# Delta rule: the scaled key products leave PSUM by ScalarE and VectorE instead of ScalarE alone, with a reordered walk

**Trace summary.** The page is one execution under the profiler, slowest core; times in us unless marked ns, Lnnn a source line. Parts: engine busy times, 40 slices in busy tenths (PEclk is TensorE's granted clock), DMA queues, the critical chain, the costliest instruction groups (busy, mean ns, idle before and its releaser), DMA issues.

```text
span 1013.2 us, 22026 instructions
## 1 busy us (share of the span) xinstructions
PE 940.2 (93%) x7958; PEld 601.1 (59%) x7958; DVE 731.4 (72%) x2866; ACT 653.3 (64%) x1531; POOL 334.9 (33%) x720
## 2 busy tenths in 40 slices
...
DMA packets 77692, 45.44 MB, mean 45 GB/s; under 512 B 53008, under 2 KB 68880, under 8 KB 77328
## 3 DMA queue, kind: packets, MB, share of 16 engines
...
## 4 chain that ended last, share of the span: by engine, by line
PE 69%; DVE 16%; ACT 7%; DMA 2%; POOL 2%; issue 2%; SPq 1%; ACTq 0%; POOLq 0%; DVEq 0%
PE psum L1102 7%; PE psum L995 7%; PE psum L921 6%; PE psum L559 6%; PE psum L1092 3%; PE psum L860 3%; PE psum L832 3%; PE psum L834 3%; DVE pool L1583 3%; PE psum L1086 3%; PE psum L1088 3%; DVE sol_t L1588 3%; PE psum L568 2%; ACT pool L1818 2%; ACT pool L2023 2%
## 5 line engine op out<-in xcount | busy, mean ns | idle before, releaser
L1804 ACT ACTIVATE pool<-psum 128x512 f32<-128x512 f32 x144 | 83.3, 596 | 58.1 <-PE psum L921 27.9
L1818 ACT ACTIVATE pool<-pool,small 128x128 f32<-128x128 f32 x224 | 91.6, 484 | 38.3 <-POOL small L2185 38.1
L559 PE MATMUL psum<-sb_const,pool 128*128 128x128 f32 x672 | 99.1, 282 | 9.6 <-ACT pool L1818 2.8
L921 PE MATMUL psum<-pool,firw 128*32 128x512 f32 (+7 forms) x960 | 106.4, 578 | 0.1
L2180 POOL TENSOR_SCALAR small<-small 128x4 f32<-128x4 f32 x88 | 22.2, 252 | 249.9 <-DVE small L1174 247.8
L559 PEld LDWEIGHTS psum<-sb_const,pool 128*128 128x128 f32 x672 | 78.3, 145 | 38.3 <-issue 19.0
L2183 POOL TENSOR_TENSOR small<-small,minus_half 128x4 f32<-128x4 f32 x88 | 92.3, 1049 | 7.3
L995 PE MATMUL psum<-pool,sb_l1a 128*128 128x512 f32 x192 | 92.1, 632 | 2.1 <-ACT pool L1804 2.1
L1102 PEld LDWEIGHTS psum<-sb_l1f,pool 128*128 128x128 f32 x640 | 78.3, 192 | 15.6 <-issue 13.9
L1102 PE MATMUL psum<-sb_l1f,pool 128*128 128x128 f32 x640 | 83.5, 278 | 0.0
L1405 DVE TENSOR_TENSOR pool<-pool,psum 128x512 f32<-128x512 f32 x80 | 52.7, 681 | 38.7 <-ACT pool L2090 16.6
...
## 6 DMA issues: line engine op xcount, KB each, us to landing
...
```

Source lines behind the costliest of these rows:

```text
L559: m = e.transpose(f.ap[:, part(b)], src[:, part(b)], ident)
L921: m = e.matmul(b4(f.ap)[32 * c:32 * c + 32, :, 4 * kg:], firw[:, col, :], vsh[:, c, :, 0:P - 4 * kg], start=n == 0, stop=n == len(kgs) - 1)
L1804: e.activation(slot(g, i), f.ap, ACT.Copy).then_inc(f.emptied, 1)
L1818: m = e.activation(dst[:, part(b)], src[:, part(b)], ACT.Identity, bias=v["nm"][:, b:b + 1], scale=v["r"][:, b:b + 1])
```

**Old kernel.**

| | before |
|---|---|
| time, median of 3 | 1013.28 us (1011.01 to 1014.31) |
| the profiled execution: its own time, its span | 1015.0 us, 1013.2 us |
| TensorE matmul busy | 940.2 us (93%) |
| VectorE busy | 731.4 us (72%) |
| ScalarE busy | 653.3 us (64%) |
| GpSimd busy | 334.9 us (33%) |
| mean granted clock of TensorE | 0.958 |

**Computes.**

```python
q = _l2norm(q)
k = _l2norm(k)
v = v * beta[..., None]
kb = k * beta[..., None]
...
A = jnp.einsum('bhncd,bhned->bhnce', kbc, kc)
eye = jnp.eye(chunk, dtype=q.dtype)
T = eye + jnp.tril(A, -1)
inv = jax.scipy.linalg.solve_triangular(T, jnp.broadcast_to(eye, T.shape), lower=True, unit_diagonal=True)
u = inv @ vc
w = inv @ kbc
```

**Patch.** Heads 0 and 1 stay with ScalarE, one operation a batch. Heads 2 and 3 go to VectorE, one operation of 128x512 a head, with the factor broadcast over the tokens. The store of the diagonal blocks waits for both engines. The walk (ORDER) is replaced by another order of the same steps.

```diff
@@ ORDER: all lines replaced; the stretch of groups 0 and 1 around b_kk
-b_ez/1 f_lt/3 c_w1/7 f_hid.0-1/3 c_ft/7 f_gw/2 b_fir.0/1 f_e.0-5/2 f_d.0-2/2 b_ag/0 b_q2/1 b_ks/1 b_sol/0 f_mu/3
...
+f_tr/3 c_hF/7 c_ft/6 b_vs/1 b_q/1 f_lg/3 f_gl/2 c_fa/6 b_qs/1 b_fir.3/0 b_sh/1 b_ez/1 b_kk/0 f_lt/3 c_w1/7 f_gw/2
+f_hid.0-1/3 f_e.0/2 b_ks/1 b_k2/1 f_e.1-4/2 b_fir.0/1 c_ft/7 f_d.0/2 b_ag/0 f_hid.5/2 b_sol/0 b_x.0/0 f_e.5/2
...
         def b_ag(g, k):
-            f = fill("b_kk", g, "h3")
-            o.wait_ge(f.emptied, f.n)
+            for h in (1, 3):
+                f = fill("b_kk", g, f"h{h}")
+                o.wait_ge(f.emptied, f.n)
...
+        def b_kk(g, k):
+            o.settle()
+            for h in range(NH // 2, NH):
+                f = full("b_kk", g, f"h{h}")
+                e.tensor_tensor(b4(slot(g, 8 + h)), b4(f.ap), rep(small[g]["gg"][:, h, :], P), ALU.mult).then_inc(f.emptied, 1)
...
         def b_kk(g, k):
             gg = small[g]["gg"]
             o.wait_ge(sem("beta_made"), g + 1)
-            for h in range(NH):
+            for h in range(NH // 2):
                 f = full("b_kk", g, f"h{h}")
                 for b in range(GB):
                     m = e.activation(slot(g, 8 + h)[:, part(b)], f.ap[:, part(b)], ACT.Copy, scale=gg[:, h, b:b + 1])
```

More of the change, by code:

```diff
@@ L38 @@
 ORDER = """
[L39 to L53, removed]
@@ L54 @@
-b_vT/0 b_gg/0 b_fir.2/0 c_pT/7 f_na/1 c_hF/6 f_lt/2 f_mu/2 f_hid.0-2/2 c_pv/7 c_nb/3 f_hid.3/2 b_tr/1 f_tr/3 c_w1/6
-b_v/1 f_hid.4-5/2 c_na/7 c_ft/6 b_vs/1 b_sh/1 f_cnt/2 b_q/1 b_k/1 f_gl/2 c_fa/6 b_qs/1 f_lg/3 c_hF/7 b_fir.3/0 b_kk/0
-b_ez/1 f_lt/3 c_w1/7 f_hid.0-1/3 c_ft/7 f_gw/2 b_fir.0/1 f_e.0-5/2 f_d.0-2/2 b_ag/0 b_q2/1 b_ks/1 b_sol/0 f_mu/3
-b_x.0-2/0 f_d.3-4/2 b_k2/1 b_vT/1 f_d.5/2 c_nb/6 b_x.3/0 f_out/2 b_x.4/0 f_cnt/3 b_x.5-6/0 c_fa/7 f_gl/3 b_x.7-10/0
-f_na/2 b_ss/1 b_fir.1/1 f_hid.2/3 b_x.11-12/0 f_hid.3/3 b_x.13-14/0 b_tr/2 b_fir.2/1 b_k/2 b_x.15/0 f_hid.4/3 b_x.16/0
@@ L59 @@
[L59 to L93, removed]
@@ L94 @@
-f_e.0-2/4 f_mu/5 g_d.0/3 g_h.3/3 g_na/1 g_na/2 f_e.3-4/4 f_d.0/4 f_e.5/4 f_lg/6 g_d.1/3 g_h.4/3 g_d.2/3 f_d.1-2/4
-g_lg/3 g_wd/3 g_h.5/3 f_cnt/5 f_lt/6 f_gl/5 f_mu/6 g_b3.0-1/3 f_hid.2/7 f_hid.1-2/5 g_d.3/3 g_h.6/3 f_d.3-5/4 f_cnt/6
-f_out/4 g_b4/3 f_gl/6 f_gw/5 g_e0/3 g_d.4/3 f_hid.3/7 f_na/4 g_d.5/3 g_e1/3 g_b5/3 f_e.0/5 f_hid.3/5 f_e.1-3/5 b_tr/4
-f_gw/6 f_hid.4/7 f_e.0-1/6 b_k/4 g_out/1 b_v/4 b_vs/4 f_hid.4/5 f_e.4/5 b_q/4 f_e.2/6 g_out/2 f_d.0-1/5 g_b6/3 g_d.6/3
-f_d.2-4/5 b_qs/4 f_hid.5/5 f_e.3-4/6 f_d.0/6 f_e.5/5 f_d.1/6 b_q2/4 b_ks/4 b_k2/4 f_e.5/6 f_lg/7 f_d.5/5 f_lt/7 b_sh/4
@@ L99 @@
-b_ez/4 f_mu/7 g_h.7-9/3 b_fir.0-1/4 f_d.2-4/6 b_ss/4 f_out/5 g_d.7/3 f_cnt/7 f_na/5 b_qn/4 g_d.8-9/3 f_gl/7 f_d.5/6
-f_out/6 b_tr/5 g_b7/3 b_q/5 b_v/5 b_vT/4 b_qs/5 b_q2/5 b_gg/4 g_e2/3 g_e3/3 g_st/3 b_k/5 b_fir.2/4 f_gw/7 f_na/6
-b_fir.3/4 b_tr/6 f_e.0-4/7 b_ks/5 b_k2/5 b_vs/5 b_sh/5 f_hid.5/7 b_q/6 b_kk/4 f_e.5/7 f_d.0/7 b_ag/4 b_sol/4 b_k/6
-f_d.1/7 b_ez/5 f_d.2-5/7 f_out/7 b_v/6 b_x.0-1/4 b_ss/5 b_x.2-3/4 b_fir.0/5 b_x.4/4 b_qs/6 b_q2/6 b_x.5-6/4 b_ks/6
-b_k2/6 b_vs/6 b_sh/6 b_ez/6 g_na/3 g_out/3 b_x.7-12/4 f_na/7 b_qn/5 b_x.13-15/4 b_fir.1/5 b_x.16-17/4 b_vT/5
@@ L104 @@
-b_x.18-22/4 b_gg/5 b_x.23-39/4 b_fir.2-3/5 b_kk/5 b_x.40-41/4 b_ag/5 b_sol/5 b_x.42/4 b_fir.0/6 b_x.43-51/4 b_fir.1/6
-b_ss/6 b_x.52-61/4 b_xo/4 b_tr/7 b_rs/4 b_vT/6 b_fir.2/6 b_k/7 b_x.0/5 b_v/7 b_vs/7 b_x.1-4/5 b_qn/6 b_xt/4 b_ks/7
-b_x.5-8/5 b_gg/6 b_rl/4 b_sh/7 b_ez/7 b_x.9-13/5 b_q/7 b_x.14/5 b_k2/7 b_fir.3/6 b_kk/6 b_u.0/4 b_vT/7 b_x.15-19/5
-b_qs/7 b_x.20-22/5 b_p.0/4 b_x.23-26/5 b_q2/7 b_u.1/4 b_x.27-28/5 b_ss/7 b_x.29-31/5 b_fir.0/7 b_x.32-41/5 b_qn/7
-b_x.42-44/5 b_p.1/4 b_ag/6 b_sol/6 b_x.45-46/5 b_gg/7 b_x.0/6 b_x.47-48/5 b_x.1/6 b_x.49-50/5 b_x.2/6 b_x.51/5 b_x.3/6
@@ L109 @@
-b_x.52/5 b_x.4/6 b_x.53/5 b_x.5/6 b_x.54/5 b_x.6/6 b_x.55/5 b_fir.1-2/7 b_x.7/6 b_x.56/5 b_x.8-9/6 b_x.57/5
-b_x.10-12/6 b_x.58/5 b_x.13/6 b_x.59/5 b_x.14-16/6 b_fir.3/7 b_x.60/5 b_x.17/6 b_x.61/5 b_x.18-19/6 b_xo/5 b_x.20-24/6
-b_u.2/4 b_x.25-29/6 b_kk/7 b_x.30-32/6 b_rs/5 b_x.33/6 b_p.2/4 b_at/4 b_x.34-35/6 b_u.3/4 b_x.36-37/6 b_us/4 b_xt/5
-b_x.38-40/6 b_rl/5 b_u.0/5 b_x.41-48/6 b_o/4 b_x.49-50/6 b_p.0/5 b_oT/4 b_x.51/6 b_ag/7 b_x.52/6 b_sol/7 b_u.1/5
-b_x.53/6 b_x.0/7 b_x.54/6 b_x.1-5/7 b_x.55/6 b_x.6-8/7 b_x.56/6 b_x.9/7 b_x.57/6 b_x.10/7 b_x.58/6 b_x.11-14/7
@@ L114 @@
-b_x.59/6 b_x.15-17/7 b_x.60/6 b_x.18/7 b_oF/4 b_x.61/6 b_x.19-21/7 b_p.1/5 b_x.22-28/7 b_r.0/4 b_u.2/5 b_x.29/7 b_xo/6
-b_x.30/7 b_p.2/5 b_x.31-33/7 b_at/5 b_x.34-36/7 b_u.3/5 b_rs/6 b_r.1/4 b_x.37-38/7 b_us/5 b_xt/6 b_x.39-40/7 b_rl/6
-b_x.41-43/7 b_u.0/6 b_o/5 b_x.44-47/7 b_p.0/6 b_x.48-49/7 b_lg/4 b_x.50/7 b_u.1/6 b_x.51/7 b_oT/5 b_x.52-53/7 b_p.1/6
-b_x.54/7 b_lt/4 b_x.55-58/7 b_w/4 b_x.59-60/7 b_oF/5 b_x.61/7 b_u.2/6 b_mx.0-1/4 b_xo/7 b_rs/7 b_mx.2-3/4 b_ac/4
-b_xt/7 b_rl/7 b_r.0/5 b_p.2/6 b_ms/4 b_at/6 b_r.1/5 b_u.0/7 b_u.3/6 b_on/4 b_us/6 b_lg/5 b_lt/5 b_p.0/7 b_w/5 b_nF/4
@@ L119 @@
-b_o/6 b_u.1/7 b_wo/4 b_oT/6 b_p.1/7 y_v/4 y_k/4 b_u.2/7 b_mx.0-2/5 b_p.2/7 b_na/4 b_oF/6 b_mx.3/5 y_tr/4 b_at/7
-b_u.3/7 y_q/4 b_ac/5 b_ms/5 b_r.0/6 y_sc/4 y_ex/4 b_r.1/6 b_us/7 b_o/7 y_pT/4 b_lg/6 b_on/5 b_nF/5 b_oT/7 b_lt/6
-y_pv/4 b_w/6 b_oF/7 b_mx.0-3/6 y_na/4 b_r.0/7 b_ac/6 g_tr/4 b_ms/6 b_wo/5 b_r.1/7 g_h.0-1/4 b_na/5 b_on/6 y_k/5 y_k/6
-g_b0/4 g_lg/4 b_nF/6 y_tr/5 b_lg/7 g_h.2/4 b_wo/6 y_q/5 g_b1/4 g_d.0/4 g_h.3/4 y_v/5 b_lt/7 b_w/7 g_d.1/4 g_b2/4
-b_na/6 y_v/6 y_sc/5 b_mx.0/7 g_wd/4 b_mx.1-2/7 y_ex/5 g_h.4/4 g_d.2-3/4 g_e0/4 b_mx.3/7 y_tr/6 g_b3.0-1/4 y_q/6 b_ac/7
@@ L124 @@
-b_ms/7 g_h.5/4 y_pT/5 y_sc/6 g_b4/4 y_ex/6 y_pv/5 g_d.4-5/4 g_h.6-7/4 y_na/5 g_h.8/4 g_d.6/4 b_on/7 b_nF/7 y_k/7
-g_tr/5 g_h.9/4 y_pT/6 b_wo/7 g_h.0-1/5 g_b0/5 y_pv/6 g_d.0/5 b_na/7 y_tr/7 g_h.2/5 g_d.1/5 y_q/7 g_h.3/5 y_na/6
-g_d.2/5 g_h.4-5/5 g_b5/4 g_d.3/5 g_lg/5 g_wd/5 y_v/7 y_sc/7 g_tr/6 g_e1/4 y_ex/7 g_h.6/5 g_d.7-8/4 g_b6/4 g_b0/6
-g_d.4/5 g_b1/5 y_pT/7 g_e0/5 g_h.7/5 g_d.5/5 g_h.8/5 y_pv/7 g_d.9/4 g_b7/4 g_b1/6 g_b2/5 g_b2/6 g_h.0/6 g_b3.0/5
-g_b3.0/6 g_e2/4 g_e3/4 g_st/4 g_b3.1/5 g_b3.1/6 g_lg/6 g_d.0/6 y_na/7 g_b4/5 g_na/4 g_tr/7 g_e1/5 g_h.1-2/6 g_b5/5
@@ L129 @@
-g_b0/7 g_b4/6 g_b1/7 g_lg/7 g_h.0-1/7 g_b2/7 g_h.3/6 g_b6/5 g_d.0/7 g_b5/6 g_b3.0-1/7 g_b4/7 g_wd/6 g_wd/7 g_h.2-3/7
-g_d.1/7 g_d.1/6 g_d.2/7 g_b5/7 g_h.4/7 g_b6/6 g_b6/7 g_d.3/7 g_h.4/6 g_d.2-3/6 g_h.5-6/7 g_h.5-6/6 g_b7/5 g_d.4/6
-g_d.4/7 g_d.6-7/5 g_b7/6 g_e2/5 g_e2/6 g_h.9/5 g_h.7/6 g_h.7/7 g_d.5/6 g_h.8/6 g_d.6-7/6 g_h.9/6 g_e0/6 g_e1/6 g_d.5/7
-g_e0/7 g_d.8-9/5 g_e3/5 g_b7/7 g_d.8-9/6 g_st/5 g_d.6/7 g_h.8-9/7 g_e1/7 g_out/4 g_d.7/7 g_e3/6 g_st/6 g_na/5 g_na/6
-g_e2/7 g_d.8-9/7 g_e3/7 g_st/7 g_na/7 g_out/5 g_out/6 g_out/7
+a_y/0 a_y/1 a_load/0 s_a a_ga/0 a_ga/1 a_s0/0 a_km/0 a_km/1 a_kt/0 a_s0/1 a_err/0 a_kt/1 a_dots/0 a_y/2 a_y/3 a_err/1
@@ new lines @@
+a_s0/2 a_dots/1 c_v/0 a_c/0 a_s0/3 a_ga/2 a_ga/3 s_m s_x a_y/6 a_s1/0 c_v/1 a_out/0 c_v/2 a_km/2 a_km/3 c_v/3 a_kt/2
+a_c/1 a_s0/6 a_y/7 a_kt/3 a_err/2 a_err/3 a_s1/1 a_dots/2 a_na/0 s_f s_b1 a_out/1 a_dots/3 a_ga/6 x_tr/0 a_s0/7 x_v/0
+a_ga/7 a_c/2 x_q/0 a_km/6 a_km/7 a_na/1 c_v/6 x_sc/0 a_s1/2 x_tr/1 s_b2 x_q/1 x_ex/0 a_out/2 x_sc/1 a_c/3 x_v/1 x_pT/0
+x_ex/1 x_pv/0 a_na/2 x_pT/1 s_y s_g1 a_kt/6 x_na/0 x_pv/1 a_s1/3 x_hF/0 x_tr/2 a_err/6 a_dots/6 x_na/1 c_q/0 a_kt/7
+x_q/2 c_sc/0 c_ex/0 x_hF/1 x_sc/2 a_err/7 a_out/3 c_pT/0 x_ex/2 c_pv/0 a_dots/7 c_q/1 s_g2 a_na/3 x_v/2 c_sc/1 c_na/0
@@ new lines @@
+x_tr/3 x_pT/2 a_c/6 c_hF/0 c_w1/0 c_ex/1 a_s1/6 x_pv/2 c_ft/0 a_c/7 x_q/3 c_pT/1 x_sc/3 x_na/2 c_fa/0 a_s1/7 x_hF/2
+x_ex/3 c_nb/0 a_out/6 a_out/7 c_pv/1 c_q/2 s_g3 c_v/7 x_pT/3 f_tr/0 x_v/3 a_na/6 a_na/7 c_sc/2 f_lg/0 x_pv/3 c_ex/2
+x_tr/6 x_tr/7 f_lt/0 f_mu/0 c_na/1 f_hid.0-1/0 x_na/3 f_hid.2-4/0 c_hF/1 x_hF/3 f_cnt/0 f_hid.5/0 f_gl/0 x_q/6 x_q/7
+c_q/3 x_sc/6 c_pT/2 c_w1/1 x_sc/7 x_ex/6 c_sc/3 f_gw/0 c_ft/1 c_pv/2 c_ex/3 f_e.0-1/0 x_v/6 f_e.2-4/0 c_fa/1 c_pT/3
+c_na/2 s_g4 x_ex/7 x_v/7 f_d.0-1/0 c_pv/3 f_d.2/0 c_nb/1 f_e.5/0 x_pT/6 f_d.3-5/0 f_tr/1 f_out/0 x_pv/6 c_na/3 f_lg/1
@@ new lines @@
+x_pT/7 f_lt/1 f_na/0 x_pv/7 f_mu/1 c_hF/2 x_na/6 b_tr/0 f_hid.0-1/1 b_q/0 c_w1/2 x_hF/6 c_hF/3 f_hid.2/1 f_cnt/1
+b_qs/0 b_q2/0 b_v/0 c_w1/3 a_load/1 x_na/7 b_k/0 f_gl/1 c_ft/2 c_q/6 x_hF/7 f_hid.3-5/1 f_gw/1 b_vs/0 c_q/7 f_e.0-2/1
+c_sc/6 c_fa/2 b_ks/0 b_k2/0 c_sc/7 c_ex/6 b_sh/0 b_ez/0 f_e.3-4/1 c_nb/2 c_ft/3 f_d.0/1 b_ss/0 f_e.5/1 f_d.1-3/1
+c_pT/6 c_ex/7 f_d.4-5/1 f_out/1 c_pv/6 b_qn/0 c_fa/3 b_vT/0 f_tr/2 b_fir.0-1/0 b_gg/0 f_na/1 f_lg/2 b_fir.2/0 c_na/6
+f_lt/2 b_tr/1 f_mu/2 f_hid.0-1/2 c_pT/7 f_hid.2/2 c_pv/7 b_k/1 c_hF/6 b_v/1 c_nb/3 c_w1/6 c_na/7 f_cnt/2 f_hid.3-4/2
@@ new lines @@
+f_tr/3 c_hF/7 c_ft/6 b_vs/1 b_q/1 f_lg/3 f_gl/2 c_fa/6 b_qs/1 b_fir.3/0 b_sh/1 b_ez/1 b_kk/0 f_lt/3 c_w1/7 f_gw/2
+f_hid.0-1/3 f_e.0/2 b_ks/1 b_k2/1 f_e.1-4/2 b_fir.0/1 c_ft/7 f_d.0/2 b_ag/0 f_hid.5/2 b_sol/0 b_x.0/0 f_e.5/2
+b_x.1-2/0 f_d.1-4/2 f_mu/3 f_d.5/2 f_out/2 b_x.3/0 c_fa/7 f_hid.2/3 b_x.4/0 f_hid.3/3 b_q2/1 b_x.5/0 f_hid.4/3 b_x.6/0
```

(17 more changed lines are left out.)

61 lines of the change are left out of this document (60 added, 1 removed).

**Forecast.** In the second layer's delta rule it took VectorE as nearly full, TensorE not the limit everywhere. 8.5 us off less 5.5 us added gave 3 us faster; with the reordering's slight lean to a gain, 1009 us, range 996 to 1021.

**After the run.** New time over old: 0.9951, so close to no change.

The changed kernel took 1007.35 us (median of 4, 1006.91 to 1009.33) beside 1013.48 us before (median of 4): ratio 0.9951, 95% interval 0.9927 to 0.9975, so 6.1 us faster. In a second set of runs it took 1007.50 us beside 1013.32 us: ratio 0.9943 (0.9915 to 0.997). The ratios are formed from the runs themselves and differ by up to 0.2% from the quotient of the medians that stand beside them.

The account below looks back on a forecast made before the run.

Parts of the forecast that it names:

- The copies' 4.25 us: Second layer's delta rule: ScalarE's sixteen copies delay the solve in four of eight groups; eight copies offer 8.5 us.
- VectorE's products: Second layer's delta rule: two added 684 ns operations a group, 11 us in all, delaying solves by 5.5 us at most.
- ScalarE's relief: Fewer scaled copies in the second layer's delta rule relieve ScalarE of 17 us, mostly off the path.
- The walk is worth some 6 us either way: Reordering throughout, groups 0 to 7, priced by no row: some 6 us either way, slight lean to a gain.
- The way to the slower side: Both delta-rule stages: VectorE's in-order queue stalls solves, TensorE starves and loses clock; near 1019 us, chance of slower 0.28.

**Why the prediction was right in the time and wrong in the reasons.**

The forecast was 1009 us (996 to 1021), faster; 1007.35 us was measured. The sum behind it was not what happened, and that 1009 lies so near to 1007.35 is luck.

**The main cause.** Neither half of the change gains by itself: the new walk alone took 1.003 of the time before (1.0003 to 1.0058), the split alone 1.0034 (1.0013 to 1.0055), both together 0.9951 and, in a second set of runs, 0.9943. So they gain only together. The new walk is 5 to 6 us ahead at 244 us in every kernel that has it. What it needs the split for is read from the profiles. In the second delta-rule stage it lays the work of the three engines so that VectorE has little else to do while ScalarE makes its copies: with sixteen copies of 4.23 us in a row, short ScalarE operations that TensorE or VectorE wait for stand behind them, and VectorE stands idle for 2.9, 2.3 and 2.8 us at three such places. With eight copies these waits all but go. Over 115 us of that stage VectorE is 7 to 9 us less idle (busy 105.5 us against 96.2 with no split, 105.3 against 98.4 with the split in the other four groups) and pays 5.2 us of products for it, so it gains. In the old walk the split frees only 2.5 us there (103.6 against 101.1 us busy) for the same 5.2 us, so it loses. This balance is argued from single profiled executions; the times below are what shows where the split pays. With the split taken out of groups 4 to 7 alone the new walk took 6.7 us more (1014.16 against 1007.50), out of groups 0 to 3 alone 3.2 us more (1010.72). No run shortened ScalarE's copies without also making the store earlier; the two are told apart only by what VectorE waited for: 8.1 us behind the copies at the three places, against 2.3 us for a solve's data in all eight groups of the new walk without the split.

**Step by step.**

- *The copies' 4.25 us stand on the chain in four groups, so halving them offers 4 x 2.1 = 8.5 us.* This step failed in its worth, and a little in its size: in those four groups (0, 2, 3 and 5) the store left 2.0, 1.6, 1.2 and 2.1 us sooner after TensorE's last key product, 6.8 us in all. A piece on the chain is not worth its length when the next engine is nearly full: the solve's start waited for its data in four groups, but for 4.9 us in all. VectorE's first operation of each solve in the kernel before, and the same line in the changed kernel (what its engine waited for):

```profile
L1579 DVE COPY pool<-sb_const x8: 416/424/429, 237.8 to 778.5; 128x512 f32<-128x512 f32 x8
its engine sat idle before it (us, times) until:
  DMA pool<-scratch_kk: 4.9, 4
```

```profile
L1586 DVE COPY pool<-sb_const x8: 398/420/422, 229.5 to 773.0; 128x512 f32<-128x512 f32 x8
its engine sat idle before it (us, times) until:
who waited for it (us, times):
```

  After the change no solve waits for its data; VectorE comes to each from other work. In the old walk the earlier store could give 4.9 us of VectorE's time at most: with the split alone that wait was down to 1.5 us, and the kernel was still slower (1019.48 us beside 1015.0).
- *VectorE's products cost 1.4 us a group, 11 us in all, of which 5.5 are exposed.* The size was right: 684 ns each, 1.29 us a pair, 10.3 us in all. Their exposure depends on the walk, by what VectorE saves elsewhere: in the old one 2.5 us of idle time went against 5.2 us of products in each of the two stages, so about 5.5 us in all were exposed (an estimate from the busy times). That is the forecast's figure, but the 8.5 us on the other side did not come. In the new one 7 to 9 us of idle time went in the second stage.
- *ScalarE's relief is mostly off the path.* This failed, and it is where the gain lies. With the new walk alone, ScalarE's half of a product of group 4 was ready to go at 737.8 us and ran at 740.8, behind the sixteen copies; TensorE waited 4.28 us and VectorE 2.83 us. In the changed kernel ScalarE does the same pair at 735.3 and 737.1 us; TensorE still waits 3.88 us, but VectorE, which has its own products to do in that time, goes on without a gap. The Trainium skill, page "TensorE: Matmul & The Clock Gate", section "Architectural detail: the array is 16× 32×32, not 1× 128×128", says that "ACT/DVE are strict FIFO". The trace agrees: the short copy starts at 740.82 us, as the sixteenth long one ends (741.05), though its data were there at 737.1.
- *The walk is worth some 6 us either way, apart from the split, with a lean to a gain.* Walk and split were added as if independent. They aren't: alone they are +0.3% and +0.34%, together -0.5%. The step should have asked what the walk would be with the old code, and no row of before could price that.
- *The way to the slower side, VectorE's queue holding products that aren't ready and stalling the solves, near 1019 us.* The time is nearly that of the split alone (1019.48 us), but the mechanism is another: VectorE waited 0.2 us in all for TensorE before the products, and reached them late, 2.9 and 3.8 us after TensorE was through in groups 5 and 6. In the new walk that is 0.2 to 1.9 us (groups 0, 1, 2, 4, 5 and 6).

So the range held and the direction was right, by errors of opposite sign: a gain from the earlier store that was counted too high, and a gain from ScalarE's shorter hold in the new walk that was counted as nothing.

**What stays open.** Which of the walk's many moves makes the 5 to 6 us up to 244 us wasn't isolated. Some of it goes with TensorE's clock: with the old walk the granted clock is 0.97 of full speed from 50 to 150 us, with the new one 1.00; that is worth 3 us at most, an estimate from these shares of 100 us, and the profiles don't say which of the two brought the other. With the new walk up to group 4 and the old order from there on, and no split, the kernel took 1011.57 us (0.9979 of before); its lead of 7.6 us at 670 us shrank by 3.6 us in the second stage, so part of the lead may be work put off. That is read from one execution, where two of the same kernel differ by 1.6 us over that stretch. What makes the split pay 3 us in groups 0 to 3 was not followed. The two halves were measured on one chip and four of the other kernels on another, each beside its own runs of the kernel before.
